# Centring of attention scores split over ScalarE, GpSimd and VectorE, 26 groups of identity matmuls, and a new merged order of two streams

## The diff under test

Of each four heads, ScalarE centres the first, GpSimd the second and third with its two-tensor operation (the maximum broadcast along the row), VectorE the fourth. All now give maximum minus score with the sign turned, so the exponential loses its scale of -1. TURNS differs, and the dictionary PADS inserts 26 "busy" steps, at positions of the list as it stands before any is inserted.

```diff
+CENTRED_BY = ('act', 'pool', 'pool', 'dve')
...
-TURNS = [5, 1, 2, 1, 1, 1, 1, 1, 1, 1, 1, 2, 2, 3, 1, 1, 1, 1, 1, 1, 1, 1, 2, 1, 1, 1, 3, 1, 4, 1, 4, 1, 3, 1, 4, 1, 3, 1, 3, 1, 1, 2, 3, 1, 1, 3, 1, 2, 1, 1, 2, 1, 1, 4, 1, 13, 1, 8]
-
-STEPS = number(layer0() + merge(TURNS, layer1(0), layer1(1)))
+TURNS = [5, 1, 2, 1, 1, 2, 1, 1, 3, 1, 1, 1, 1, 4, 1, 1, 1, 1, 1, 1, 2, 1, 2, 1, 3, 1, 3, 1, 4, 1, 4, 1, 3, 1, 1, 1, 4, 2, 2, 1, 3, 1, 1, 3, 1, 2, 1, 1, 2, 1, 1, 5, 1, 14, 1, 6]
+
+PADS = {29: 5, 57: 3, 69: 8, 107: 4, 116: 2, 140: 4, 154: 3, 156: 5, 164: 2, 180: 3, 192: 5, 217: 2, 225: 1, 260: 8, 263: 1, 265: 2, 291: 1, 311: 7, 326: 6, 340: 1, 357: 2, 359: 4, 379: 4, 381: 12, 382: 8, 390: 1}
+
+def padded(steps):
+
+    for at, count in sorted(PADS.items(), reverse=True):
+        steps.insert(at, ("busy", ALL, count))
+    return steps
+
+
+STEPS = number(padded(layer0() + merge(TURNS, layer1(0), layer1(1))))
...
-                for k in range(3):
-                    x = sc_s[:, soft_slot(h, k), :]
+                for k in centred_heads("pool"):
+                    x, top = sc_s[:, soft_slot(h, k), :], top_slot(h, k)
                     g.wait_ge(scored, 4 * h + k + 1)
-                    t.done(g.tensor_scalar(x, x, nmax[:, top_slot(h, k):top_slot(h, k) + 1], None, ALU.subtract), centred)
+                    t.done(g.tensor_tensor(x, nmax[:, top:top + 1].to_broadcast([P, SEQ]), x, ALU.subtract), centred["pool"])
...
-                        t.done(act.activation(pT[:, (2 * h + e) % 8, :], TURN_BANKS[e][:, :], ACT.Exp, scale=-1.0), weights)
+                        t.done(act.activation(pT[:, (2 * h + e) % 8, :], TURN_BANKS[e][:, :], ACT.Exp), weights)
+
+                if u in AT_MAX:
+
+                    h = 2 * m0 + AT_MAX.index(u)
+                    for k in centred_heads("act"):
+                        x, top = sc_s[:, soft_slot(h, k), :], top_slot(h, k)
+                        act.wait_ge(scored, 4 * h + k + 1)
+                        t.done(act.activation(x, x, ACT.Identity, bias=nmax[:, top:top + 1], scale=-1.0), centred["act"])
...
-                            if k < 3:
-                                pe.wait_ge(centred, 3 * h + k + 1)
-                            else:
-                                pe.wait_ge(centred_dve, h + 1)
+                            pe.wait_ge(centred[CENTRED_BY[k]], centred_before(h, k) + 1)
...
-                    x = sc_s[:, soft_slot(h, 3), :]
-                    t.settle(scored)
-                    t.done(v.tensor_scalar(x, x, nmax[:, top_slot(h, 3):top_slot(h, 3) + 1], None, ALU.subtract), centred_dve)
+                    for k in centred_heads("dve"):
+                        x, top = sc_s[:, soft_slot(h, k), :], top_slot(h, k)
+                        t.settle(scored)
+                        t.done(v.tensor_scalar(x, x, nmax[:, top:top + 1], -1.0, ALU.subtract, ALU.mult), centred["dve"])
```

More of the change, by code:

```diff
@@ L353, in build @@
         q_ready, k2_ready, km_act, km_dve, km_pool = (sem(n) for n in ("q_ready", "k2_ready", "km_act", "km_dve", "km_pool"))
-        qk, scored, centred, ptT = sem("qk"), sem("scored"), sem("centred"), sem("ptT")
-        centred_dve, weights, pv = sem("centred_dve"), sem("weights"), sem("pv")
+        qk, scored, ptT = sem("qk"), sem("scored"), sem("ptT")
+        centred = {who: sem(f"centred_{who}") for who in sorted(set(CENTRED_BY))}
+        weights, pv = sem("weights"), sem("pv")
         o_saved, o_turned, o_norm = sem("o_saved"), sem("o_turned"), sem("o_norm")
@@ L407, in top_slot, with centred_heads, centred_before @@
             return (4 * h + k) % HEADS
+        def centred_heads(who):
+            return [k for k in range(4) if CENTRED_BY[k] == who]
+        def centred_before(h, k):
+            return CENTRED_BY.count(CENTRED_BY[k]) * h + CENTRED_BY[:k].count(CENTRED_BY[k])
         def pair_width(s):
```

## The computation

```python
def _mha(q_in, k_in, v_in, mask, Wq, bq, Wk, bk, Wv, bv, Wo, bo):
    ...
    scores = jnp.einsum('bhqd,bhkd->bhqk', q, k) / math.sqrt(dk)
    scores = jnp.where(mask == 0, jnp.float32(-1000000000.0), scores)
    attn = jax.nn.softmax(scores, axis=-1)
    ctx = jnp.einsum('bhqk,bhkd->bhqd', attn, v)
    ...
x = x + _L0_xattn_ref(...)
x = x + _L0_ffn_ref(...)
x = x + _L1_xattn_ref(...)
x = x + _L1_ffn_ref(...)
```

## Where the time went without the edit

| what | value |
|---|---|
| median time of three runs | 188.83 us |
| the profiled execution's own time | 186.71 us |
| its span on the slowest core | 184.9 us (181.2 to 184.9 over the cores) |
| TensorE matmul busy, share of the span | 147.2 us, 80% |
| VectorE, ScalarE, GpSimd busy | 100.4, 78.6, 64.7 us |
| GpSimd subtraction L537, 128x256, x48 | 43.5 us, 924 ns each |
| GpSimd two-tensor product L522, 128x256, x4 | 2.9 us, 724 ns each |
| ScalarE copy of a 128x256 tile (L633) | 0.38 us |
| TensorE busy of 10 us, granted clock, 85 to 95 us | 8.96 us, 0.50 |
| the same, 95 to 105 us | 8.75 us, 1.00 |
| the same, 115 to 125 us | 8.24 us, 0.52 |
| the same, 145 to 155 us | 7.65 us, 0.56 |
| the same, 155 to 165 us | 7.93 us, 0.59 |

### One profiled run, no edit

The page is one execution under the profiler, slowest core; times in us unless marked ns, Lnnn a source line. Parts: engine busy times, 40 slices in busy tenths (PEclk is TensorE's granted clock), DMA queues, the critical chain, the costliest instruction groups (busy, mean ns, idle before and its releaser), DMA issues.

```text
span 184.9 us, 4439 instructions; the slowest of 8 cores (181.2 to 184.9 us)
## 1 busy us (share of the span) xinstructions
PE 147.2 (80%) x1690; PEld 117.4 (63%) x1690; DVE 100.4 (54%) x433; ACT 78.6 (42%) x203; POOL 64.7 (35%) x93
## 2 busy tenths in 40 slices
PE   0799989957999999576898865698759575994984
PEld 0476678836899999454576643276538444893874
DVE  2375464364333445546728923825799356746573
ACT  2425664554753345142235552125434622473640
POOL 6200012002800000109759940669779100213160
PEclk9999999999999999996579999559999855588589
DMA  6865786866000000000000000000000000000000
GB/s 117 219 194 157 250 214 208 209 185 233 4 0 4 0 0 0 2 4 0 2 0 4 0 4 0 0 2 4 0 0 4 2 0 0 5 0 14 0 0 18
DMA packets 4309, 9.50 MB, mean 51 GB/s; under 512 B 560, under 2 KB 2496, under 8 KB 4288
## 3 DMA queue, kind: packets, MB, share of 16 engines
q1 hardware_dynamic: 4000, 9.01, 17.2%
q10 hardware_dynamic: 288, 0.20, 0.3%
HBM read 9.08 MB, written 0.13 MB: 50 GB/s over the span
## 4 chain that ended last, share of the span: by engine, by line
PE 62%; DVE 14%; POOL 9%; ACT 7%; issue 5%; DMA 2%; DVEq 0%; ACTq 0%
POOL soft L537 9%; PE bank L1061 8%; PE bank L1045 7%; PE bank L1102 6%; PE bank L982 6%; PE bank L947 5%; PE bank L867 5%; PE bank L964 4%; PE bank L877 3%; PE bank L891 3%; PE bank L762 2%; DMA xs<-x_in 2%; PE bank L1119 2%; DVE stats L1221 2%; ACT pT L641 1%
## 5 line engine op out<-in xcount | busy, mean ns | idle before, releaser
L537 POOL TENSOR_SCALAR soft<-soft,nmax 128x256 f32<-128x256 f32 x48 | 43.5, 924 | 17.9 <-DVE nmax L1335 17.9
L1335 DVE CUSTOM_DVE_ANT_0 soft<-bank,mbias 128x256 f32<-128x256 f32 x64 | 23.3, 418 | 14.5 <-PE bank L947 14.4
L982 PE MATMUL bank<-idt,soft 128*128 128x128 f32 x128 | 23.1, 323 | 6.1 <-POOL soft L537 4.5
L641 ACT ACTIVATE pT<-bank 128x512 f32<-128x512 f32 x32 | 18.2, 595 | 19.6 <-PE bank L982 19.3
L982 PEld LDWEIGHTS bank<-idt,soft 128*128 128x128 f32 x128 | 16.7, 164 | 12.8 <-issue 8.5
L1468 DVE SCALAR_TENSOR_TENSOR bs<-bank,comb,bs 128x128 f32<-128x128 f32 x30 | 9.1, 347 | 14.3 <-PE bank L1061 14.1
L609 ACT ACTIVATE soft<-hid,nmax 128x160 f32<-128x160 f32 (+7 forms) x32 | 10.7, 403 | 13.4 <-DVE nmax L1303 11.3
L1102 PE MATMUL bank<-xT,wm_s 128*128 128x128 f32 x72 | 15.0, 383 | 0.0
L1303 DVE CUSTOM_DVE_ANT_0 hid<-bank,shift_bias 128x160 f32<-128x160 f32 (+7 forms) x32 | 8.0, 305 | 11.9 <-PE bank L877 11.9
L1102 PEld LDWEIGHTS bank<-xT,wm_s 128*128 128x128 f32 x72 | 13.7, 286 | 0.6 <-issue 0.4
L504 POOL TENSOR_TENSOR bs<-ns,row 128x128 f32<-128x128 f32 (+1 forms) x5 | 2.5, 510 | 32.7 <-DVE ns L1233 27.7
(11 more groups left out here) (174 smaller groups left out, 270.0 us busy)
## 6 DMA issues: line engine op xcount, KB each, us to landing
w_s<-w_in SPq DMA_DIRECT2D x8, 512.0 KB, 5.4
wm_s<-wm_in SPq DMA_DIRECT2D x3, 576.0 KB, 5.0
row<-rows_in SPq DMA_DIRECT2D x1, 640.0 KB, 5.2
wf_s<-wf_in SPq DMA_DIRECT2D x1, 512.0 KB, 4.8
wa_s<-wa_in SPq DMA_DIRECT2D x1, 384.0 KB, 4.6
mbias<-mask_s_in SPq DMA_DIRECT2D x1, 256.0 KB, 4.1
mbias<-mask_c_in SPq DMA_DIRECT2D x1, 256.0 KB, 5.2
wa_s<-wa_in SPq DMA_DIRECT2D x1, 192.0 KB, 5.6
```

The lines of the kernel that those rows point to most:

```text
L537: t.done(g.tensor_scalar(x, x, nmax[:, top_slot(h, k):top_slot(h, k) + 1], None, ALU.subtract), centred)
L641: t.done(act.activation(pT[:, (2 * h + e) % 8, :], TURN_BANKS[e][:, :], ACT.Exp, scale=-1.0), weights)
L982: ins = pe.transpose(bank_[:, at:at + P], sc_s[:, soft_slot(h, k), P * tc:P * (tc + 1)], idt[:, :])
L1335: t.done(v.tensor_tensor_reduce(sc_s[:, soft_slot(h, k), :], SCORE_BANKS[c][:, SEQ * half:SEQ * (half + 1)], mbias[:, a - 1, b, :], -SCALE ...
```

## On the chip

The edit cost 2.0% of the run time.

| | before | after |
|---|---|---|
| median time | 188.72 us (188.09 to 188.99) | 192.64 us (191.88 to 206.43) |
| ratio, with its 95% interval | | 1.0204 (1.0123 to 1.0285) |
| the profiled execution's own time | 186.71 us | 191.88 us |
| span, slowest core | 184.9 us | 190.1 us |
| mean granted clock by core | 0.880 to 0.916 | 0.955 to 0.973 |

The kernel is 2% slower. A median here is over all runs of a kernel, a ratio only over those outside a slower state of the chip, into which one run in four of the kernel after (206.43 us) and of the split centring alone (190.90 us) fell, so kernels are compared with each other by their ratios.

What follows compares the result with a forecast made beforehand. Layer 1 was taken as bound by GpSimd's centring alternating with TensorE, itself slow where its clock is 0.5. Sum: 188.8 + 13.1 (tail) - 4 (centring) - 5 (clock) + 3 (inner groups) = 195.9 us; predicted 196, range 191 to 202 us.

Steps and rivals of the forecast that it cites:

- The main cause: Behind the last real matmul: 68 identity matmuls take 15.4 us, 2.3 us of it hidden, so the end moves 13.1 us later.
- The centring: Layer 1: about 2 x 0.72 instead of 2.73 us of GpSimd per four heads; TensorE takes over, so 4 us gained, not 20.
- about 0.4 us: Layer 1 centring: ScalarE's part for each four heads, said to run beside GpSimd's.
- The inner groups: Nine groups before the end: 36 matmuls, 8 us, most in TensorE's idle time; charged 3 us, and may keep the clock up.
- The clock: Four slow stretches: about 33 us of busy time near half clock, worth at most 15 us; a third counted, 5 us.

## Looking back

### Why the prediction was right, and which of its terms were off

The forecast was 196 us (191 to 202), slower; 192.64 us were measured.

**The main cause, right.** PADS has positions up to 390 and the list has 182 steps, so sixteen groups land behind the last step and one between the last matmul and "back": 68 matmuls after the work. The forecast priced them at 15.4 us, less 2.3 us that the final addition and the store hide, 13.1 us. They lasted 15.19 us in the trace. Taken out of the changed kernel they bring it from 192.64 to 179.60 us, 13.0 us by these medians and 12.3 us by their ratios, each to the kernel before as it ran beside them; added alone to the kernel before they cost 13.6 us (13.4 by the ratio). This is the whole reason that the kernel is slower.

**The centring, mis-sized.** The forecast gave the split over three engines 4 us, on the ground that TensorE, busy 8.75 of 10 us in one stretch, would take GpSimd's place. The split as made, in the old order and without groups, is worth 2.6 us (ratio 0.986). Its parts go opposite ways. With three heads still on GpSimd and only its operation changed, with the turned sign (629 ns against 924), the kernel took 179.93 us, 6.8 us less than before by the ratio (0.964). Giving one of these heads to ScalarE, which the forecast took as free relief of "about 0.4 us" beside GpSimd, costs some 4 us of that: ScalarE's operation takes 507 ns, stands in the chain for 2.1 us, and TensorE is busy 3.9 us longer for the same matmuls (145.9 against 142.0 us on the median core).

**The order of the streams, left out.** The forecast had no term for it. Alone on the kernel before it is worth nothing (ratio 1.0012, 0.9974 to 1.005), where GpSimd at 924 ns an operation is 18.8 us of the chain between 90 and 150 us. On top of the split centring it is worth 4.8 us (ratio 0.986 to 0.9603), and TensorE's busy time on the median core falls from 145.9 to 143.2 us. That wins back what ScalarE's head costs, but goes no further than the new operation in the old order without that head (180.66 against 179.93 us). The new order with three heads on GpSimd was not tried.

**The inner groups, nearly right and not resolved.** The forecast charged 3 us for 36 matmuls and expected 5 us back by the clock, net 2. With them the time is 179.60 us, without them 180.66, a gain of 1 us within the noise. The granted clock did rise, by the dies' medians from 0.923 to 0.961 and 0.952. TensorE's busy time on the median core went from 143.2 to 145.6 us, although 36 matmuls at 0.223 us are 8.0 us: by this estimate its other work took some 5.6 us less, about what the forecast expected, and the groups cost more than the 3 us it charged.

**The clock, right in kind.** The forecast held that about 33 us of matmul time run near half clock in four stretches and that more regular work would lift them in part. The table of windows for the kernel after (first the stretch and its length, then busy us of TensorE, its weight loads, VectorE, ScalarE and GpSimd, then the granted clock) shows one of them:

```profile
80.00:85.00 5.00, 4.69 (x28) 3.97 (x29) 1.89 (x7) 1.85 (x5) 0.10 (x1) 0.66 0.00 0
85.00:90.00 5.00, 5.00 (x47) 4.14 (x47) 4.84 (x23) 2.53 (x6) 2.55 (x5) 1.00 0.00 0
90.00:95.00 5.00, 4.22 (x67) 3.28 (x66) 3.73 (x17) 3.12 (x7) 2.18 (x4) 1.00 0.01 3
```

and for the kernel before:

```profile
80.00:85.00 5.00, 2.96 (x24) 1.64 (x23) 3.47 (x16) 1.50 (x4) 1.95 (x3) 0.98 0.01 3
85.00:90.00 5.00, 4.70 (x27) 3.20 (x28) 2.29 (x12) 1.19 (x2) 3.90 (x5) 0.50 0.00 0
90.00:95.00 5.00, 4.27 (x44) 3.21 (x43) 2.82 (x14) 1.94 (x4) 5.00 (x6) 0.50 0.00 2
```

Before, TensorE had little to do from 83 to 85 us (0.47 of 2 us busy), and the clock was then 0.50 (the lower level, 1.2 GHz) for 10 us. After, on this core, the clock fell earlier: it was 0.50 from 81 to 84 us, in which TensorE was busy all the time, and that is part of why 4.69 of 5 us count as busy. It had begun to rise before the eight identity matmuls of this stretch began at 84.73 us (0.88 from 84.0 to 84.7 us) and stayed at 1.00 to 95 us. So these tables do not show that the group raised it.

From 90 to 95 us the clock was 0.50 on six cores of the kernel before (0.86 and 0.87 on the others), and 1.00 on all eight after. Without any group it was 1.00 on five of eight cores with the split alone (0.50 to 0.53 on the other three), 1.00 on seven with the new order as well, and 0.98 to 1.00 on all with three heads on GpSimd. So the clock of this stretch rises with the shorter centring alone; what the groups add to that was not isolated.

The Trainium skill, page "TensorE: Matmul & The Clock Gate", section "What's actually happening", puts it so: "the default state is throttled, and activity releases the throttle". The trace agrees in that the clock fell after a pause of TensorE; but on the slowest core of the kernel before, TensorE was busy for 8.96 of the 10 us from 85 to 95 us and the clock stayed at 0.50 all that time.

**The sum, and some luck.** Taken one after the other, by the ratios: the split 2.6, the order 4.8 and the groups 1.0 us make 8.4 us of gain, and the tail costs 12.3, which leaves the kernel 3.9 us slower. The forecast's inner terms made 6 us (4 for the centring, 5 for the clock, less 3 for the groups). They came near 8.4 in part by luck: the centring as made gave less than its term, and the order, which had none, made up for it. These 2.4 us are most of the distance between 196 and 192.64; the rest is the tail, 13.1 forecast against 12.3 by the ratios.

### What to carry to other kernels

Work put into a list by position has to be checked against the length of the list: an insertion past the end is silent, and what is issued behind the last real instruction is paid in full, less what the store hides. When one edit swaps an operation, moves it to other engines and reorders the work, price each alone. Here the cheaper operation by itself gave 6.8 us, the engine that seemed free took some 4 of them back, and the new order paid for about that much (4.8 us). The new order showed nothing while GpSimd was on the chain for 18.8 us, and was worth 4.8 us once it was off it: a reordering that measures as nothing is worth another try after the limit has moved.

### What the runs showed of the hardware that was not expected

GpSimd's subtraction of a per-row value from 128x256 float32 took 924 ns as a tensor-scalar operation and 612 ns as a two-tensor one with that value broadcast along the row. The two-tensor product of two full 128x256 tiles takes 724 ns. So in these runs the operation with two tensor operands is the faster one, and with a broadcast operand it was faster still (there with a subtraction in place of the product).

VectorE's centring took 687 ns beside the split centring (683 to 691 over its sixteen) and 380 ns on average beside three two-tensor operations (the median was 354, the longest 786). In the kernel before, where it only subtracts and does not turn the sign, it took 489 ns beside three of the old kind. The timeline of the changed kernel has:

```profile
85.45 1.18 POOL L556 TENSOR_TENSOR soft<-nmax,soft 128x256 f32<-128x256 f32 x2 [5.35 <-DVE nmax L1359]
86.10 0.68 DVE L1365 TENSOR_SCALAR soft<-soft,nmax 128x256 f32<-128x256 f32 x1
```

and that of the kernel with three heads on GpSimd:

```profile
83.16 3.58 POOL L556 TENSOR_TENSOR soft<-nmax,soft 128x256 f32<-128x256 f32 x6 [4.31 <-DVE nmax L1359]
84.15 0.35 DVE L1365 TENSOR_SCALAR soft<-soft,nmax 128x256 f32<-128x256 f32 x1
```

In both the subtraction ends some 0.15 us after a GpSimd operation ends: 86.78 against 86.63 in the first, 84.50 against 83.16 + 2 x 0.60 = 84.36 in the second. So in these two its length goes with how far into GpSimd's operation it starts. The Trainium skill, page "SBUF — State Buffer", section "Who interferes with whom", says that a VectorE tensor-scalar operation can take the port pair that it shares with GpSimd, and that the second to come is fully blocked until the first is done. By that rule, these two traces agree. The kernel before does not fit it: there the subtraction that starts at 98.01 us lasts 0.54 us and ends at 98.55 us, while GpSimd, in operations of about 0.91 us since 97.03 us, is in its second until some 98.84 us. For GpSimd's tensor-scalar operation the measurement decides. How much of the 4 us that ScalarE's head costs comes from the longer VectorE operation was not tried.
